# Between attention and the last experts: early counts in bf16, sums by TensorE, decay in a bank, filler products moved

## The chip, the cores and the metric

The kernel runs on the 8 cores of one Trainium2 chip. Each core computes one sequence of the batch to its end, and the eight share nothing while they run. The metric is the device time of the slowest core, in microseconds. Times are from a program that runs on all cores at once; the kernel before took 357.32 us (median of 3 runs, 357.12 to 358.37).

An engine is TensorE (PE in the profile, its weight loads PEld), VectorE (DVE), ScalarE (ACT), GpSimd (POOL) or SyncE (SP). PE writes to PSUM, which has eight banks of 128 x 512 float32 numbers; the other operands lie in SBUF.

## The reference

Two decoder layers over x of shape 8 x 256 x 128, each with three parts, all behind a norm and added to x:

```python
x = x + L0_attn(norm(x))            # a gated recurrence over 256 steps
x = x + L0_xattn(norm(x), ctx, ...) # 16 heads, softmax with a distance bias
x = x + L0_ffn(norm(x))             # 8 experts, 2 for a token, with a capacity
x = x + L1_attn(norm(x))            # linear attention: a decayed sum of k v
x = x + L1_xattn(norm(x), ctx, ...) # 4 heads, exponential gates over the steps
x = x + L1_ffn(norm(x))             # 8 experts, 2 for a token
```

The first expert part counts: a token is dropped by an expert that has had `capacity` tokens before it, in the order of all eight sequences.

```python
flat_e = k_idx.reshape(-1)
onehot = jax.nn.one_hot(flat_e, E, dtype=jnp.int32)
rank = jnp.take_along_axis(jnp.cumsum(onehot, axis=0) - 1, flat_e[:, None], axis=1)[:, 0]
keep = rank < capacity
...
combined = jnp.sum(pair_out.reshape(N, K, H) * k_probs[..., None], axis=1)
```

and the linear attention is, step by step, with a gate for each head and step:

```python
S = g_t[:, :, None, None] * S + k_t[..., :, None] * v_t[..., None, :]
y_t = jnp.einsum('bhi,bhij->bhj', q_t, S)
```

## The kernel before

A core's own sequence is its slot 0. For the counts it must know which experts the tokens of the other seven sequences choose, so it computes the recurrence and the softmax attention of all eight sequences (slots 0 to 7), and of the other seven only the router's logits. That part, called attention below, takes the first 262 us. Its four engines carry out lists of steps that are merged by due times (`together`, `course`): each step yields a number, and the one with the smallest number is written next into its engine's queue. So `rnn`, `proj`, `attention`, `outcome`, `own_route` and `first_moe` run side by side. What follows is in plain order: `combine`, `middle`, `tail`, `second_moe`, each function once for each engine. An engine's queue is carried out in order, and engines wait for each other on semaphores.

What follows attention, for slot 0 alone:

- `outcome(7)`, the last slot: ScalarE copies the weighted values out of their bank (L709), PE brings them to heads (L971), VectorE divides and sums (L1415 to L1438) and chooses two experts for each token (L1393 to L1403); `sel_other` (L1444) marks the choice where that sequence stands in front of the own one.
- `combine`: PE counts in float32, with a triangle (`earlier`) and with ones against `sel`, the own choice, `chosen`, the sum over slots 1 to 6 made by GpSimd (L579), and `sel_other` of slot 7 (L1041 to L1053). VectorE compares with the capacity (L1508) and cuts the gates (L1509). Then ScalarE weighs experts 0 to 2 in place (L740) and GpSimd adds them (L593), while VectorE adds experts 3 to 7 to x (L1517, ten operations); L1521 adds both sums to `x_mid`.
- `middle`: the norm, with GpSimd's power for the root (L526) and PE's turn (L815); then linear attention. PE spreads keys and queries (L1071, L1079, selection matrices of float32), GpSimd multiplies keys by values (L604; VectorE the first, L1543), VectorE scans with the decay `gT` (L1546, L1554) and multiplies by the queries (L1560), PE folds back (L1087). Four rounds, i from 0 to 3. After a second norm come the gates of the fourth part: two scans over the steps (L1579, L1581), PE spreads the row maxima over the partitions (L1136, `mrow`), ScalarE takes exponents, GpSimd cuts the triangle, VectorE multiplies (L1594), PE weighs (L1141 to L1143, 24 rows).
- `tail`: the norm of the heads; its `hvar_ready` (L1632) is what PE's last filler waits for.
- `second_moe`: PE bound, up and down products of eight experts (L1170, L1001).

`keep_clock(n)` (L810) issues n products of 128 x 256 zeros into bank 6, which nobody reads: fillers that keep PE busy. A float32 product is two rows of the profile.

The lines that the change touches most:

```python
KEY_BANKS, QUERY_BANKS = (3, 4, 0, 1), (5, 6, 2, 5)
...
link(nc.vector.tensor_scalar(gT, gT, 0.5, 0.5, ALU.mult, ALU.add))
...
pe.wait_ge(hvar_ready.sem, 1)
keep_clock(7)
```

Of the kernel before, what the change touches and what calls it, by code (L numbers as in the profile page):

```python
# [21 lines left out]
P = 128  # L22
# [48 lines left out]
LATER_PACK = (("earlier", (P,)), ("ones", (P,)), ("lower", (NE, NE)), ("pick", (HD, P)), ("w_l", (4, D)), ("wg_raw", (H,)),  # L71
# [37 lines left out]
def decoder(nc, a, out):  # L109
    with ExitStack() as ctx:  # L110
# [25 lines left out]
        later_pack, (earlier, ones, lower, pick, w_l, wg_raw, bg_l, b_up, gk_raw, onw) = packed("later_pack", LATER_PACK)  # L136
# [87 lines left out]
        sel_other = sb("sel_other", [P, NT, NE])  # L224
        chosen = sb("chosen", [P, NT, NE])
# [12 lines left out]
        gT = scratch(7, S)  # L238
        kv = scratch(8, 2, 2, S)
# [34 lines left out]
        later_done = ctx.enter_context(nc.semaphore("later_done"))  # L274
        fold_psum = ctx.enter_context(nc.semaphore("fold_psum"))
# [63 lines left out]
        weighed_sum = sig("weighed_sum", ACT_EXPERTS - 1)  # L339
# [65 lines left out]
        KEY_BANKS, QUERY_BANKS = (3, 4, 0, 1), (5, 6, 2, 5)  # L405
# [9 lines left out]
        def course(rnn, proj, attention, outcome, own_route, first_moe, combine, middle, tail, second_moe):  # L415
# [3 lines left out]
                         *[outcome(k) for k in slots], own_route(), first_moe())  # L419
# [89 lines left out]
        def _(pool):  # L509
# [289 lines left out]
        def _(pe):  # L799
# [229 lines left out]

            def combine():  # L1030

                pe.wait_ge(later_in, 16 * LATER_LOADS)
                pe.wait_ge(own_choice.sem, 1)

                pe.wait_ge(scaled_ready.sem, SLOTS - 1)

                def ranks(n):
                    return bank[ROUTE][:, S + n * NE:S + (n + 1) * NE]


                nc.tensor.matmul(ranks(0), earlier[:], sel[:, 0], start=True, stop=False, skip_group_check=True)  # L1041
                for n in range(1, NT):
                    nc.tensor.matmul(ranks(n), earlier[:], sel[:, n], start=False, stop=False, skip_group_check=True)
                    for m in range(n):
                        nc.tensor.matmul(ranks(n), ones[:], sel[:, m], start=False, stop=False, skip_group_check=True)
# [721 lines left out]
```

## Time and profile before

| | |
|---|---|
| median of 3 runs | 357.32 us (357.12 to 358.37) |
| profiled execution | 359.26 us |
| span of its slowest core, core 7 | 357.2 us |
| spans of the other cores | 353.4 to 356.7 us |
| granted TensorE clock of core 7, mean | 0.926 of full |
| busy, of the page's span of 356.4 us | PE 89%, DVE 67%, ACT 68%, POOL 20% |

The busy shares are means over parts that differ: in attention PE is busy nearly throughout, behind it the engines take turns. The chain of waits is followed back from the last instruction; each piece is an instruction, or the time in which an engine waited for nothing that the profile shows ("issue").

### The profile page before, as it was taken

The numbers are of one execution on the slowest core, as the hardware profiler recorded it, in microseconds if no ns is written. First come the engines' busy times: TensorE is split into PE (matmuls) and PEld (weight loads), VectorE is DVE, ScalarE is ACT, GpSimd is POOL, SyncE is SP. The second block draws the span as 40 slices with busy tenths as digits, with TensorE's granted clock in tenths as the row PEclk, the third lists the DMA queues.
The fourth block names the chain that finished last, engine by engine and source line by source line (L and its number), as shares of the span: only waits on it lengthen the run. The fifth ranks groups of instructions, "written<-read, shape, count | busy, mean of one in ns | idle before, by whom it ended". The sixth has DMA issues, their size and how long they took to land.

```text
span 356.4 us, 8323 instructions; the slowest of 8 cores (353.4 to 357.2 us)
## 1 busy us (share of the span) xinstructions
PE 315.8 (89%) x2788; PEld 253.2 (71%) x2788; DVE 240.5 (67%) x973; ACT 241.7 (68%) x559; POOL 72.0 (20%) x96
## 2 busy tenths in 40 slices
PE   4864598999999999999999999999979887878996
PEld 3643475787677877877877877788758665657996
DVE  4266468869989969979969877766736684454212
ACT  1573059999999899899899899988932304305351
POOL 4141231241350250241241140000002220120000
PEclk9688559999999999999999999999976999559999
DMA  7702707916727425506106016840300000000000
GB/s 210 236 18 71 162 4 164 291 46 162 172 60 158 127 59 135 150 26 148 25 24 153 20 34 157 241 121 2 118 4 0 0 0 2 0 0 0 4 0 15
DMA packets 26114, 29.56 MB, mean 83 GB/s; under 512 B 2764, under 2 KB 21460, under 8 KB 24792
## 3 DMA queue, kind: packets, MB, share of 16 engines
q1 hardware_dynamic: 26072, 29.03, 31.7%
q8 instruction: 22, 0.36, 0.4%
q14 instruction: 20, 0.16, 0.2%
HBM read 24.70 MB, written 4.33 MB: 81 GB/s over the span
## 4 chain that ended last, share of the span: by engine, by line
PE 60%; DVE 16%; ACT 9%; issue 8%; DMA 4%; POOL 1%; SPq 1%; DVEq 0%; ACTq 0%; POOLq 0%
PE bank L916 12%; PE bank L1001 8%; PE bank L938 8%; PE bank L836 6%; PE bank L897 5%; ACT prob L693 4%; PE bank L1170 4%; PE bank L1020 3%; DMA kr<-bounce_k 2%; PE bank L845 2%; PE bank L815 2%; PE bank L810 2%; DVE mix L1274 2%; ACT pT L680 1%; DVE n_rnn_xn L1229 1%
## 5 line engine op out<-in xcount | busy, mean ns | idle before, releaser
L693 ACT ACTIVATE prob<-mix,mneg 128x256 f32<-128x256 f32 x256 | 120.4, 512 | 7.4 <-DVE mneg L1378 7.3
L1378 DVE CUSTOM_DVE_ANT_0 mix<-bank,nb 128x256 f32<-128x256 f32 x256 | 97.3, 419 | 21.3 <-PE bank L897 14.9
L916 PE MATMUL bank<-rnn_pack,prob 128*128 128x128 f32 x512 | 81.2, 281 | 0.1
L680 ACT COPY pT<-bank 128x512 f32<-128x512 f32 x112 | 65.1, 581 | 4.9 <-PE bank L916 4.4
L916 PEld LDWEIGHTS bank<-rnn_pack,prob 128*128 128x128 f32 x512 | 57.4, 142 | 14.8 <-issue 11.8
L897 PE MATMUL bank<-kr,qr 72*128 72x256 bf16 x256 | 50.1, 279 | 2.5 <-DMA kr<-bounce_k 2.3
L938 PE MATMUL bank<-pT,v_pad 128*32 128x128 f32 x1024 | 41.2, 278 | 3.1 <-ACT pT L680 3.0
L938 PEld LDWEIGHTS bank<-pT,v_pad 128*32 128x32 f32 x1024 | 24.3, 109 | 18.7 <-issue 10.6
L836 PE MATMUL bank<-n_rnn_xnT,rnn_pack 128*128 128x256 f32 x96 | 31.6, 440 | 1.8 <-ACT n_rnn_xnT L635 0.9
L897 PEld LDWEIGHTS bank<-kr,qr 72*128 72x128 bf16 x256 | 25.2, 101 | 9.6 <-DMA kr<-bounce_k 2.7
L1001 PE MATMUL bank<-w_down,hid 128*128 128x128 f32 x256 | 31.2, 276 | 0.0
L1001 PEld LDWEIGHTS bank<-w_down,hid 128*128 128x128 f32 x256 | 30.2, 192 | 0.7 <-issue 0.3
L810 PE MATMUL bank<-idle_zeros 128*128 128x256 f32 x78 | 24.3, 474 | 3.9 <-DVE mstat L1632 2.7
L649 ACT ACTIVATE mix<-bank,b_rnn_half 128x256 f32<-128x256 f32 x48 | 21.0, 477 | 8.6 <-PE bank L836 8.6
L810 PEld LDWEIGHTS bank<-idle_zeros 128*128 128x128 f32 x78 | 18.6, 247 | 7.6 <-DVE mstat L1632 2.8
L836 PEld LDWEIGHTS bank<-n_rnn_xnT,rnn_pack 128*128 128x128 f32 x96 | 18.4, 222 | 5.3 <-ACT mix L649 1.9
L1378 DVE DVE_READ_ACCUMULATOR2_ANT mneg<- 128x1 f32 x256 | 21.4, 84 | 0.0
L792 ACT ACTIVATE hid<-bank,later_pack 128x256 f32<-128x256 f32 x32 | 13.1, 475 | 11.9 <-PE bank L1170 11.7
L635 ACT COPY n_rnn_xnT<-bank 128x256 f32<-128x256 f32 x10 | 3.8, 380 | 22.2 <-PE bank L815 22.2
L1659 DVE SCALAR_TENSOR_TENSOR x_e<-bank,gate,x_e 128x128 f32<-128x128 f32 x16 | 4.9, 346 | 20.2 <-PE bank L1001 20.2
L559 POOL TENSOR_TENSOR mix<-mix,qk_p 128x512 f32<-128x512 f32 x7 | 8.1, 1160 | 48.0 <-DVE qk_p L1326 48.0
L845 PE MATMUL bank<-rnn_pack,mix 128*128 128x128 f32 x64 | 10.0, 303 | 8.2 <-DVE mix L1285 8.2
(251 smaller groups left out, 475.2 us busy)
## 6 DMA issues: line engine op xcount, KB each, us to landing
qr<-bounce_q SPq DMA_DIRECT2D x24, 192.0 KB
kr<-bounce_k SPq DMA_DIRECT2D x24, 192.0 KB
w_up<-in_w_up SPq DMA_DIRECT2D x8, 512.0 KB, 8.0
w_down<-in_w_down SPq DMA_DIRECT2D x8, 512.0 KB, 10.4
nb<-in_dist SPq DMA_DIRECT2D x8, 256.0 KB, 6.5
bounce_q<-qk_p SPq DMA_DIRECT2D x8, 192.0 KB, 2.6
bounce_k<-qk_p SPq DMA_DIRECT2D x8, 192.0 KB, 3.0
later_pack<-in_later_pack SPq DMA_DIRECT2D x1, 1028.5 KB
```

Source lines behind the costliest of these rows:

```text
L649: last = nc.scalar.activation(dst[:, e], gate_bank(k, g)[:, e * S:(e + 1) * S], ACT.Tanh, bias=b_rnn_half[:, g * EH + e:g * EH + e + 1], s ...
L680: nc.scalar.copy(pT[:, unit % PT_RING], bank[TURN + unit % 2][:]).then_inc(pT_act.sem, 1)
L693: last = nc.scalar.activation(prob[:, unit % PROB_RING, j], sc[:, unit % SC_RING, j], ACT.Exp, scale=-1.0, bias=mneg[:, k % 2, col:col + 1])
L810: nc.tensor.matmul(bank[idle][:, 0:S], idle_zeros[:, 0:P], idle_zeros[:], start=True, stop=True)
L836: last = nc.tensor.matmul(gate_bank(k, g)[:, half(e)], w_rnn[:, c * P:(c + 1) * P], n_rnn.xnT[:], start=True, stop=True)
L845: last = nc.tensor.matmul(bank[RNN][:, tok(n)], hT[:, e, tok(n)], wd_rnn[:, e], start=(e == 0), stop=(e == EH - 1))
L897: last = nc.tensor.matmul(bank[SCORE + unit % 2][:, half(j)], qr[:, k % 2, h, tok(qt)], kr[:, k % 2, h, :], start=True, stop=True)
L916: last = nc.tensor.transpose(bank[TURN + unit % 2][:, tok(NT * j + kt)], prob[:, unit % PROB_RING, j, tok(kt)], ident[:])
L938: last = nc.tensor.matmul(bank[VALUE][g * GROUP:(g + 1) * GROUP, to:to + P], window, pT[:, unit % PT_RING, tok(NT * j + kt)], start=first, ...
L1001: last = nc.tensor.matmul(to[:, tok(n)], hid[:, e % HID_RING, c, tok(n)], w_down[:, e, c], start=(c == 0), stop=(c == FC - 1))
L1170: last = nc.tensor.matmul(bank[2 * (e % 2) + c2][:, half(c)], w_up[:, e, f:f + P], n_moe.xnT[:], start=True, stop=True)
L1378: last = nc.vector.tensor_tensor_reduce(sc[:, unit % SC_RING, j], bank[SCORE + unit % 2][:, j * S:(j + 1) * S], nb[:, k, qt], 1.0, BIG, AL ...
```

## The change

- The triangle and the ones are one array, `earlier_and_ones`, copied once to bf16 (`counting`); the choices `sel_own`, `sel_other` and `chosen` are bf16 too. `known_ranks` issues the counts of the own sequence and of slots 1 to 6 ahead of L971, with one filler product behind them. Only the counts of slot 7 stand in `combine`. Both token tiles are counted in one product of 16 columns. The counts go to bank 0 (`RNN`) instead of bank 2.
- Eight filler products stand in front of the wait for slot 7's choice.
- The comparison with the capacity and the cut of the gates are one operation; the half that stood in it goes into the gates, earlier.
- The three weighed experts are summed by PE with the identity, in bank 1 (`PROJ`), behind one filler product; GpSimd's additions go.
- The decay is written to bank 0 (`decay_l`), and the scans read it there; so the third round of keys takes bank 3, and waits for `kv_ready`.
- The filler behind `qk` has ten products instead of five; in the tail five stand ahead of the wait for `hvar_ready` and nine behind it, instead of seven behind.

```diff
+        sel_own = sb("sel_own", [P, NT, NE], BF16)
+        sel_other = sb("sel_other", [P, NT, NE], BF16)
+        chosen = sb("chosen", [P, NT, NE], BF16)
+        counting = sb("counting", [P, 2, P], BF16)
+        decay_l = bank[0][:, 0:S]
-        KEY_BANKS, QUERY_BANKS = (3, 4, 0, 1), (5, 6, 2, 5)
+        KEY_BANKS, QUERY_BANKS = (3, 4, 3, 1), (5, 6, 2, 5)
...
             def combine():                                   # GpSimd
-                for e in range(1, ACT_EXPERTS):
-                    pool.wait_ge(expert_weighed.sem, e + 1)
-                    if e >= 2:
-                        pool.wait_ge(weighed_sum.sem, e - 1)
-                    nc.gpsimd.tensor_tensor(y_exp[:, 0], y_exp[:, 0], y_exp[:, e], ALU.add).then_inc(weighed_sum.sem, 1)
+                pass
...
+            def known_ranks():                               # TensorE
+                yield out_at(SLOTS - 1, 0.05)
+                pe.wait_ge(counting_set, 1)
+                pe.wait_ge(own_choice.sem, 2)
+                pe.wait_ge(hid_ready[0].sem, 2 * NE)
+                nc.tensor.matmul(ranks(0, 1), counting[:, 0], sel_own[:, 0], start=True, stop=False, skip_group_check=True)
+                for n in range(1, NT):
+                    nc.tensor.matmul(ranks(n, n + 1), counting[:, 0], sel_own[:, n], start=False, stop=False, skip_group_check=True)
+                    for m in range(n):
+                        nc.tensor.matmul(ranks(n, n + 1), counting[:, 1], sel_own[:, m], start=False, stop=False, skip_group_check=True)
+                pe.wait_ge(choice_added.sem, SLOTS - 2)
+                for m in range(NT):
+                    nc.tensor.matmul(ranks(0, NT), counting[:, 1], every(chosen[:, m]), start=False, stop=False, skip_group_check=True)
+                keep_clock(1)
...
             def combine():                                   # TensorE
+                keep_clock(8)
                 pe.wait_ge(choice_made.sem, SLOTS - 1)
+                for m in range(NT):
+                    last = nc.tensor.matmul(ranks(0, NT), counting[:, 1], every(sel_other[:, m]), start=False, stop=m == NT - 1,
+                                            skip_group_check=True)
                 last.then_inc(rank_psum.sem, 1)
+                pe.wait_ge(expert_weighed.sem, 1)
+                keep_clock(1)
+                for e in range(ACT_EXPERTS):
+                    pe.wait_ge(expert_weighed.sem, e + 1)
+                    last = nc.tensor.matmul(bank[PROJ][:, 0:S], ident[:], y_exp[:, e].rearrange("p n d -> p (n d)"),
+                                            start=e == 0, stop=e == ACT_EXPERTS - 1)
+                last.then_inc(weighed_sum.sem, 1)
...
                 def spread_k(i):
+                    if i == 2:
+                        pe.wait_ge(kv_ready.sem, 1)
...
-                keep_clock(5)
+                keep_clock(10)
...
             def tail():
+                keep_clock(5)
                 pe.wait_ge(hvar_ready.sem, 1)
-                keep_clock(7)
+                keep_clock(9)
...
                 nc.vector.tensor_scalar(sel[:], cnt[:], TOPK - 0.5, None, ALU.is_lt).then_inc(own_choice.sem, 1)
+                nc.vector.tensor_scalar(sel_own[:], cnt[:], TOPK - 0.5, None, ALU.is_lt).then_inc(own_choice.sem, 1)
...
+                nc.vector.tensor_copy(counting[:], earlier_and_ones[:]).then_inc(counting_set, 1)
...
-                link(nc.vector.tensor_scalar(cnt[:], ranks, CAPACITY - 0.5, 0.5, ALU.is_lt, ALU.mult))
-                nc.vector.tensor_tensor(gate[:], gate[:], cnt[:], ALU.mult).then_inc(gates_cut.sem, 1)
+                nc.vector.scalar_tensor_tensor(gate[:], ranks, CAPACITY - 0.5, gate[:], ALU.is_lt, ALU.mult).then_inc(gates_cut.sem, 1)
...
-                link(nc.vector.tensor_tensor(x_mid[:], x_e0[:], y_exp[:, 0], ALU.add))
+                link(nc.vector.tensor_tensor(x_mid[:], tiles(bank[PROJ][:, 0:S]), x_e0[:], ALU.add))
...
-                link(nc.vector.tensor_scalar(gT, gT, 0.5, 0.5, ALU.mult, ALU.add))
+                link(nc.vector.tensor_scalar(decay_l, gT, 0.5, 0.5, ALU.mult, ALU.add))
...
-                        last = nc.vector.tensor_tensor_scan(st[:, i % 2, r], gT, kv[:, i % 2, r], 0.0, ALU.mult, ALU.add)
+                        last = nc.vector.tensor_tensor_scan(st[:, i % 2, r], decay_l, kv[:, i % 2, r], 0.0, ALU.mult, ALU.add)
```

PE's queue from the last weighting of attention (L938) to the turn of the next norm (L815), before (a row stands for one product here; `idle_zeros` are the fillers):

```order
L938 MATMUL bank<-pT,v_pad 32x128 x7
L971 MATMUL bank<-spot_wowr,value 128x108 [waits scaled_ready,value_ready]
L971 MATMUL bank<-spot_wowr,value 128x36
L971 MATMUL bank<-spot_wowr,value 128x108
L971 MATMUL bank<-spot_wowr,value 128x36
L1041 MATMUL bank<-sel,later_pack 128x8 [waits scaled_ready,own_choice,later_in]
L1043 MATMUL bank<-sel,later_pack 128x8
L1045 MATMUL bank<-sel,later_pack 128x8
L1049 MATMUL bank<-chosen,later_pack 128x8 [waits choice_added]
L1049 MATMUL bank<-chosen,later_pack 128x8 x3
L1053 MATMUL bank<-sel_other,later_pack 128x8 [waits choice_made]
L1053 MATMUL bank<-sel_other,later_pack 128x8 x3
```

The same place of PE's queue now, from the early counts to the sum of the weighed experts:

```order
L1042 MATMUL bank<-sel_own,counting 128x8 [waits hid_ready0,own_choice,counting_set]
L1044 MATMUL bank<-sel_own,counting 128x8
L1046 MATMUL bank<-sel_own,counting 128x8
L1049 MATMUL bank<-chosen,counting 128x16 [waits choice_added]
L1049 MATMUL bank<-chosen,counting 128x16
L810 MATMUL bank<-idle_zeros 128x256
L971 MATMUL bank<-spot_wowr,value 128x108 [waits scaled_ready,value_ready]
...
L810 MATMUL bank<-idle_zeros 128x256 x8
L1057 MATMUL bank<-sel_other,counting 128x16 [waits choice_made]
L1057 MATMUL bank<-sel_other,counting 128x16
L810 MATMUL bank<-idle_zeros 128x256 [waits expert_weighed]
L1064 MATMUL bank<-y_exp,rnn_pack 128x256 [waits expert_weighed] x3
```

Eleven products of counting stood behind L971; five smaller ones now stand ahead of it and two behind it, with nine fillers around them, and one filler and three sums follow. In both kernels a filler of nine products and the turn L815 come next.

PE's queue at the end of the weighting and in the tail, before:

```order
L1141 MATMUL bank<-ctx_tok,mix 128x33 [waits c_ready]
L1142 MATMUL bank<-ctx_tok,mix 128x33
L1143 MATMUL bank<-ctx_tok,mix 128x33
L810 MATMUL bank<-idle_zeros 128x256 [waits hvar_ready]
L810 MATMUL bank<-idle_zeros 128x256 x6
L815 MATMUL bank<-rnn_pack,n_moe_xn 128x128 [waits xn_ready5]
```

and now, where the weighting's lines are L1155 to L1157:

```order
L1155 MATMUL bank<-ctx_tok,mix 128x33 [waits c_ready]
L1156 MATMUL bank<-ctx_tok,mix 128x33
L1157 MATMUL bank<-ctx_tok,mix 128x33
L810 MATMUL bank<-idle_zeros 128x256 x5
L810 MATMUL bank<-idle_zeros 128x256 [waits hvar_ready]
L810 MATMUL bank<-idle_zeros 128x256 x8
```

Five fillers have come in front of the wait for `hvar_ready` and two more behind it. On VectorE two operations are added during attention (the bf16 copy of the own choice and that of `earlier_and_ones`) and one goes in `combine`; otherwise its order, like ScalarE's, is as before. GpSimd loses its two additions.

## Rows read from the trace of the kernel before

**Rows 1.** Windows of core 7 (stretch, length, busy time and instructions by engine, PEclk).

```profile
263.70:273.80 10.10, 9.10 (x35) 8.27 (x35) 6.62 (x21) 1.86 (x6) 1.70 (x2) 0.50 0.01 2
273.95:304.50 30.55, 23.64 (x129) 18.36 (x128) 20.14 (x45) 7.37 (x13) 5.67 (x5) 1.00 0.00 1
304.60:321.60 17.00, 13.88 (x46) 11.05 (x45) 7.76 (x27) 2.81 (x9) 4.07 (x6) 0.50 0.00 0
...
308.70:314.05 5.35, 5.33 (x24) 5.19 (x24) 1.66 (x3) 0.95 (x4) 0.81 (x2) 0.50 0.00 0
```

**Rows 2.** Chain of waits after attention (start us, us, what).

```profile
268.44 1.72 PE bank L1053 x8
...
274.29 0.44 DVE x_mid L1521
```

**Rows 3.** Chain of waits in the last experts.

```profile
330.69 1.73 PE bank L1170 x8
```

**Rows 4.** Timeline around the counts (start us, us, engine, line, operation, idle before).

```profile
262.98 1.33 PE L971 MATMUL bank<-spot_wowr,value 128*128 128x108 f32 x8 [0.69 <-ACT value L709]
265.31 0.57 PE L1041 MATMUL bank<-sel,later_pack 128*128 128x8 f32 x2 [1.00 <-DVE head_logit L1419]
...
267.44 0.23 DVE L1444 TENSOR_SCALAR sel_other<-cnt,att_pack 128x16 f32<-128x16 f32 x1
...
270.00 4.32 PE L810 MATMUL bank<-idle_zeros 128*128 128x256 f32 x10
...
277.33 0.44 PE L815 MATMUL bank<-rnn_pack,n_rnn_xn 128*128 128x128 f32 x2 [1.28 <-DVE n_rnn_xn L1229]
```

**Rows 5.** Timeline of the weighed experts.

```profile
270.60 1.86 ACT L740 ACTIVATE y_exp<-y_exp,gate 128x128 f32<-128x128 f32 x6 [7.67 <-DVE gate L1509]
...
270.61 1.66 DVE L1517 SCALAR_TENSOR_TENSOR x_e<-y_exp,gate,x_e 128x128 f32<-128x128 f32 x6
...
271.96 1.89 POOL L593 TENSOR_TENSOR y_exp<-y_exp 128x256 f32<-128x256 f32 x2 [13.82 <-ACT y_exp L740]
```

**Rows 6.** Groups by shape, VectorE, 262 to 323 (count, busy us, mean ns).

```profile
L1534 DVE TENSOR_SCALAR mix<-bank 128x256 f32<-128x256 f32 x2 | 0.8, 425 | 1.7 <-PE bank L1066 1.7
...
L1564 DVE TENSOR_TENSOR x_lin<-bank,x_mid 128x256 f32<-128x256 f32 x1 | 0.4, 425 | 1.2 <-PE bank L1087 1.2
L1639 DVE TENSOR_TENSOR mix<-mix,mstat 128x256 f32<-128x256 f32 x1 | 0.4, 425 | 1.1 <-POOL mstat L620 1.1
...
L1546 DVE TENSOR_SCALAR mix<-mix 128x256 f32<-128x256 f32 x1 | 0.3, 285 | 0.0
```

**Rows 7.** Chain of waits from the row maxima to the last turn.

```profile
304.23 1.67 PE bank L1136 x4
...
316.70 5.73 PE bank L810 x14
322.44 0.23 PE bank L815 x2
```

**Rows 8.** Timeline of linear attention, GpSimd and VectorE.

```profile
283.11 1.74 POOL L604 TENSOR_TENSOR mix<-mix 128x512 f32<-128x512 f32 x1 [6.47 <-ACT mix L760]
...
283.82 0.69 DVE L1560 TENSOR_TENSOR mix<-bank,mix 128x512 f32<-128x512 f32 x1
...
284.88 1.75 DVE L1554 TENSOR_TENSOR_SCAN mix<-mix 128x256 f32<-128x256 f32 x1 [0.37 <-POOL mix L604]
...
287.39 1.26 POOL L604 TENSOR_TENSOR mix<-mix 128x512 f32<-128x512 f32 x1 [1.30 <-ACT mix L760]
```

**Rows 9.** Chain of waits in linear attention.

```profile
289.82 0.25 DVE mix L1560
...
290.43 1.27 DVE mix L1554 x2
...
292.47 1.17 PE bank L1087 x8
```

**Rows 10.** Timeline of the filler behind the fourth part's first products.

```profile
299.51 2.43 PE L810 MATMUL bank<-idle_zeros 128*128 128x256 f32 x10
```

More of the change, by code:

```diff
@@ L135, in decoder @@
                    dscale, bv_row, bo_row) = packed("att_pack", ATT_PACK)
-        later_pack, (earlier, ones, lower, pick, w_l, wg_raw, bg_l, b_up, gk_raw, onw) = packed("later_pack", LATER_PACK)
+        later_pack, (earlier_and_ones, lower, pick, w_l, wg_raw, bg_l, b_up, gk_raw, onw) = packed("later_pack", LATER_PACK)
         row = sb("row", [MH, MH, P])
@@ L413, in head_at, with course @@
             return 0.70 + 0.05 * h
-        def course(rnn, proj, attention, outcome, own_route, first_moe, combine, middle, tail, second_moe):
+        def course(rnn, proj, attention, outcome, own_route, first_moe, combine, middle, tail, second_moe, known_ranks=tuple):
             slots = range(SLOTS)
             side_by_side(*[rnn(k) for k in slots], *[proj(k) for k in slots], attention(),
-                         *[outcome(k) for k in slots], own_route(), first_moe())
+                         *[outcome(k) for k in slots], own_route(), first_moe(), iter(known_ranks()))
             combine()
@@ L1028, in first_moe, with ranks @@
                     down(0, e, moe_bank(e, bank[PROJ])[:, half(e % 2)])
-            def combine():
[L1032 to L1045, printed above, removed]
-                pe.wait_ge(choice_added.sem, SLOTS - 2)
-                for n in range(NT):
-                    for m in range(NT):
-                        nc.tensor.matmul(ranks(n), ones[:], chosen[:, m], start=False, stop=False, skip_group_check=True)
+            def ranks(n0, n1):
+                return bank[RNN][:, n0 * NE:n1 * NE]
@@ L1050, in combine @@
+            def combine():
+                keep_clock(8)
                 pe.wait_ge(choice_made.sem, SLOTS - 1)
-                for n in range(NT):
-                    for m in range(NT):
-                        last = nc.tensor.matmul(ranks(n), ones[:], sel_other[:, m], start=False, stop=m == NT - 1, skip_group_check=True)
+                for m in range(NT):
+                    last = nc.tensor.matmul(ranks(0, NT), counting[:, 1], every(sel_other[:, m]), start=False, stop=m == NT - 1,
+                                            skip_group_check=True)
@@ L1189, in second_moe @@
                         up(e + 2)
-            course(rnn, proj, attention, outcome, own_route, first_moe, combine, middle, tail, second_moe)
+            course(rnn, proj, attention, outcome, own_route, first_moe, combine, middle, tail, second_moe, known_ranks)
         @block.vector
@@ L1709, in _layout @@
         "center": eye - np.full((P, P), 1.0 / D, np.float32),
[L1710 to L1711 removed]
+        "earlier_and_ones": put(np.stack([np.triu(np.ones((P, P), np.float32), 1), np.ones((P, P), np.float32)], 1)),
         "lower": put(np.broadcast_to(np.tril(np.ones((NE, NE), np.float32), -1), (P, NE, NE))),
```

27 lines of the change are left out of this document (13 added, 14 removed).

## The prediction

> **What bounds the kernel now.** I read the windows first (which level the TensorE clock had when), then the chain of waits from the end of attention to the end, then the timeline around each changed line, and last the groups by shape for prices. After attention a core's work is one series: PE, VectorE, ScalarE and GpSimd wait for each other, so a microsecond taken from the chain is taken from the end. The windows show two stretches at the lower of the clock's two levels (0.50 is 1.2 GHz, 1.00 is 2.4 GHz), 263.7 to 273.8 and 304.6 to 321.6, with 1.00 between them [rows 1]. In the first of them stand the counts of the router, which end at 270.16, and ten VectorE additions, which end at 274.27 [rows 2]; in the second the row maxima, the 24 rows of the weighting and a filler. All times are those of core 7, the slowest; the profiled execution took 359.26 us for its span of 357.2, and stands 1.94 above the median of 357.32. I work out a difference, and take it off the profiled time and the median alike.
>
> Prices. A float32 product of 256 columns is two PE rows. Eight such rows took 1.73 at 1.00, 0.216 each [rows 3]; ten took 4.32 in the first low stretch, 0.43 each [rows 4].
>
> **The counts.** The last eight rows of counting end at 270.16, though the choice that they wait for is made at 267.44 + 0.23 = 267.67 [rows 2, 4]: PE was still busy with counts that could have been made before. After the change two bf16 rows wait for the choice. No row shows a bf16 product of this shape; the eight float32 rows took 1.72 at 0.50, so a row costs at most 0.22, and at least nothing. I take 0.35 for both with their start: the counts stand at 268.02. From 270.16 to 270.61 VectorE has two small operations, of which one stays: 0.22. The weighing starts at 268.24 instead of 270.61: **2.37 saved**.
>
> What may stand in the way is PE's queue. Five early bf16 rows and one product of zeros come behind the last weighting of attention, in front of L971; they fall into 0.69 us in which PE waits for ScalarE's copy [rows 4], so I cost them at nothing; without that cover, at the lower level, they are 5 x 0.22 + 2 x 0.43 = 2.0. Then eight products of zeros (16 rows) stand between L971, which ends at 264.31, and the rows that wait for the choice. At 1.00 they take 3.46 and end at 267.77 or a little earlier: about the choice. At 0.50 they take 6.9 and end at 271.2. I take the higher level: the two pauses of PE around the fall, 0.69 and 1.00, are what the zeros fill, and a pause of 1.28 behind a filler, in front of 277.33, did not make the clock fall [rows 1, 4].
>
> **The weighed experts.** VectorE's additions take 3.66, from 270.61 to 274.27. The first six take 1.66; GpSimd's two additions begin at 271.96 and last 1.89, and the rest of the ten is slow just there [rows 2, 5]. Four more at the pace of the six are 4 x 0.27, ten 2.74: **0.92 saved** without GpSimd. PE's three products with the identity follow ScalarE's weighing, which ends 1.86 after its start [rows 5]; with 0.05 to be told and 0.43 for the last product that is 2.34, hidden by VectorE's 2.74. Were that cover gone, each product would cost 0.43. The last addition reads a bank instead of SBUF: L1564, a bank and SBUF, took 425 ns; L1639, SBUF alone, 425 [rows 6]. So x_mid is 2.37 + 0.92 = 3.29 earlier.
>
> Here a rule speaks against the change. The Trainium skill (VectorE: DVE Perf Modes, The TRN2 errata) gives VectorE 62 cycles more for a PSUM source than for an SBUF one. By it some six operations on the path would each be 0.065 later, an estimate of 0.4 in all, and the sum would be 0.4 smaller; the two rows of 425 ns show no such surcharge.
>
> **The filler before the next turn.** It has 18 rows, starts at 270.00 now and has run out 1.28 before the turn [rows 4]. After the change it starts behind the third product, at 268.24 + 2.34 = 270.58, and ends at 270.58 + 18 x 0.216 = 274.47. The normalised rows are there at 277.3 - 3.29 = 274.0, so the filler is 0.5 late. A turn right behind a filler took 0.23 [rows 7], one after a pause 0.44 [rows 4]; so 0.26 of the 3.29 is lost, and **3.03 remain** at the next norm.
>
> **Linear attention.** A scan pair takes 1.27 [rows 9], yet one scan alone took 1.75 while GpSimd multiplied, and GpSimd's first product 1.74 instead of the 1.26 of its last [rows 8]. VectorE's product at 283.82, which reads one operand from a bank, took 0.69 under that same GpSimd product [rows 8]; without one the next operation follows such a product after 0.61 (289.82 to 290.43 [rows 9]), so it was hardly slowed. With the decay in a bank I expect the scans to behave like it. The decay itself takes 285 ns now (L1546); with a bank I give it the 425 of L1534, the nearest row [rows 6]: +0.14. Then, in today's times: the first product stands at 283.96, and a scan follows 0.61 after a product's start: 284.57, where GpSimd is ready at 283.11 + 1.26 = 284.37. The next scans are 1.27 + 0.02 + 0.61 = 1.90 apart: 286.47 and 288.37. GpSimd's third product begins at 287.39 as now, since its input comes from PE's unchanged order, and ends at 288.65 [rows 8]; so the last scan starts at 288.70. From the last scan to the last fold it is 292.47 - 290.43 = 2.04 [rows 9]: 290.74 instead of 292.47, **1.73 saved**. Next in line there is PE with its folds and spreads, some 0.4 earlier. If the scans gain nothing it is -0.14; a scan that reads a bank as L1534 does would be up to 0.14 longer, 0.6 on the path. Sum at the second norm: 4.76.
>
> **The filler of ten and the tail.** The filler from 299.51 took 2.43 for ten rows [rows 10]; ten more end it at 301.94 + 2.16 = 304.1, still in front of the row maxima at 304.23. Four rows there took 1.67, since the clock fell at 304.6 [rows 1, 7]; at 1.00 they are 4 x 0.216: 0.8 saved. The weighting's 24 rows took 5.35 at 0.50 [rows 1]; at 1.00, with eight such rows in 1.17 [rows 9], a step of 0.11, they are 2.7. Whether the level holds there no row shows. The fall came 2.7 after the filler (301.94 to 304.6); the same delay puts it at 306.8, in front of the first weighting, and nothing more is saved. Near bound 0.8, far bound 0.8 + 2.7 = 3.5. Behind it now stand 10 + 18 rows of zeros instead of 14. If the level comes back 4.98 after the filler's start as it did (316.70 [rows 7] to about 321.7 [rows 1]), 11.6 rows run at 0.43 and 16.4 at 0.216, 8.5 us, against 8.4 now from the weighting's end (314.05) to the turn (322.44): no loss. All 28 at 0.43 would be 12.0: 3.6 lost. I take **1.0 saved**, close to the near bound, whose row is the nearer one.
>
> **Attention.** VectorE gets two more small operations, at most 0.43 each by L1534's price; PE's and ScalarE's orders are as before. I cost them at nothing, as VectorE is busy for 67% of the span and PE for 89%; 0.5 at most.
>
> Sum: 3.03 + 1.73 + 1.0 = 5.8; 359.26 becomes 353.46, and the median **351.5**.
>
> **Rivals.** (a) The clock holds through the weighting too: 2.7 more, and 0.3 from a last filler that no longer overruns: 348.5. For it: twenty filler rows close in front. Against: PE has nothing to do between the row maxima and the first weighting. 15 in 100. (b) The clock falls at L971 all the same. It came back 3.9 after the start of a filler (270.00 to 273.9 [rows 1, 4]): nine rows of zeros at 0.43, seven at 0.216, the counts at 270.2: of the 2.37 nothing is left but 0.2, 353.7; with all 16 rows low, 355. For it: on this core the fall comes at 263.7, when the zeros have only begun. 17 in 100. (c) The scans stay as slow beside GpSimd: 5.8 - 1.87, 353.4. Against: the product at 283.82. 8 in 100. (d) Slower: the zeros hold PE up at the lower level. Thirty-four rows of zeros stand in front of the first turn behind L971; each at 0.43 makes that turn 0.21 later, and from 27 rows on the whole 5.8 is eaten. All of them low: counts at 271.5, the next filler from 274.1 to 281.8, the turn 4.5 later than now, and nothing won behind it: 361.5. Against: the clock rose in both fillers of the low stretches. 5 in 100. The forecast: 52 in 100, its own range 350.4 to 352.6. 3 in 100 are left for a change whose gain attention's altered VectorE order swallows, 357.
>
> **How the numbers follow.** The range of 349.0 to 354.6 holds the forecast, (c), nearly all of (b) and a part of (a). 0.5% (1.8 us) is about what a measurement of this kernel can tell from no change. Faster by more than that: the forecast, (a), (c) and most of (b), 0.90. Within it: the rest of (b) and the last case, 0.05. Slower: (d), 0.05.
>
> **What would show it.** The clock at 1.00 from 263 to 274, the counts' last row within 0.5 of the choice, ten additions in 2.7, scans of one length throughout, the row maxima's four rows in 0.9, and the filler before the first turn ending 0.5 after the normalised rows. The forecast is wrong if the clock falls at L971, if a scan of over 1 us is left, or if the end of the weighting is no nearer to its filler.

## The result, and the profile of the changed kernel

The changed kernel took **352.41 us** (median of four runs, 351.78 to 353.25) against 357.76 for the kernel before in the same series (357.12 to 358.37): a ratio of 0.9852, 95% interval 0.9822 to 0.9882, a gain of 5.35. On a second chip the ratio was 0.9836 (0.9803 to 0.9870). The profiled execution took 351.78 with a span of 350.0 on core 3, the slowest. The two profiled executions lie 7.5 apart, more than the medians; what they differ by ahead of the changed stretch is told below.

All times "after attention" are worked out alike: the end of a row on the timeline of a core, less the end of that core's last weighting of attention (L938). For the slowest core of before that end is 262.28, for that of after 261.22.

The windows come first (core 3 of after; the columns are those of [rows 1]).

```profile
262.60:272.70 10.10, 9.11 (x46) 7.77 (x46) 7.90 (x29) 1.86 (x6) 0.72 (x1) 1.00 0.01 2
272.90:301.70 28.80, 25.70 (x141) 20.33 (x139) 16.79 (x38) 8.93 (x19) 4.93 (x5) 1.00 0.00 1
301.90:312.00 10.10, 9.73 (x35) 8.83 (x36) 5.15 (x17) 0.94 (x4) 2.77 (x4) 0.50 0.00 0
302.27:307.40 5.13, 5.13 (x24) 5.13 (x25) 1.66 (x3) 0.57 (x2) 0.81 (x2) 0.50 0.00 0
```

The first low stretch of [rows 1] is gone, on all eight cores. The second is shorter, 10.1 instead of 17.0, yet it still covers the weighting: 24 rows of PE at 0.50. (On cores 1, 2 and 7 the clock falls later, inside the weighting, whose rows take 4.4 to 4.8 there instead of 5.3.)

The timeline of the counts, which answers to [rows 4]:

```profile
261.15 0.18 PE L1042 MATMUL bank<-sel_own,counting 128*128 128x8 bf16 x1
261.24 0.19 PE L1049 MATMUL bank<-chosen,counting 128*128 128x16 bf16 x2
261.29 0.68 PE L810 MATMUL bank<-idle_zeros 128*128 128x256 f32 x2
261.92 1.08 PE L971 MATMUL bank<-spot_wowr,value 128*128 128x108 f32 x8
262.83 3.70 PE L810 MATMUL bank<-idle_zeros 128*128 128x256 f32 x16
266.12 0.23 DVE L1459 TENSOR_SCALAR sel_other<-cnt,att_pack 128x16 bf16<-128x16 f32 x1
266.42 0.21 PE L1057 MATMUL bank<-sel_other,counting 128*128 128x16 bf16 x2
266.66 0.17 DVE L1525 SCALAR_TENSOR_TENSOR gate<-bank,gate 128x16 f32<-128x16 f32 x1 [0.30 <-PE bank L1057]
266.87 1.86 ACT L740 ACTIVATE y_exp<-y_exp,gate 128x128 f32<-128x128 f32 x6 [5.01 <-DVE gate L1525]
266.87 2.71 DVE L1533 SCALAR_TENSOR_TENSOR x_e<-y_exp,gate,x_e 128x128 f32<-128x128 f32 x10
268.15 1.46 PE L1064 MATMUL bank<-y_exp,rnn_pack 128*128 128x256 f32 x6
269.72 0.42 DVE L1537 TENSOR_TENSOR x_mid<-bank,x_e 128x256 f32<-128x256 f32 x1
...
272.10 0.60 DVE L1244 TENSOR_SCALAR n_rnn_xn<-x_mid,n_rnn_mv,n_rnn_rstd 128x128 f32<-128x128 f32 x2 [0.84 <-POOL n_rnn_rstd L530]
```

PE's pauses of 0.69 and 1.00 are filled, the early bf16 rows lie under ScalarE's copy, the sixteen rows of zeros are over as the choice comes (266.35), and weighing starts 0.52 behind it. Ten additions take 2.71 instead of 3.66.

The chain of waits from there, which answers to [rows 7, 9] (start, length, what):

```profile
269.61 3.88 PE bank L810 x18
273.50 0.23 PE bank L815 x2
...
284.67 1.28 DVE mix L1570 x2
...
286.72 1.17 PE bank L1101 x8
...
298.49 1.10 PE bank L1150 x4
...
307.60 8.40 PE bank L810 x28
316.00 0.23 PE bank L815 x2
```

The filler of nine now stands on the chain itself: the normalised rows were written by 272.70, and PE was done with the filler at 273.50, 0.80 later. The tail's filler is on it too, as it was.

Linear attention, GpSimd and VectorE ([rows 8] of before):

```profile
278.14 0.42 DVE L1562 TENSOR_SCALAR bank<-mix 128x256 f32<-128x256 f32 x1
278.60 1.27 DVE L1570 TENSOR_TENSOR_SCAN mix<-bank,mix 128x256 f32<-128x256 f32 x2
279.06 1.27 POOL L604 TENSOR_TENSOR mix<-mix 128x512 f32<-128x512 f32 x1 [6.99 <-ACT mix L760]
280.51 1.26 DVE L1570 TENSOR_TENSOR_SCAN mix<-bank,mix 128x256 f32<-128x256 f32 x2
283.37 1.27 POOL L604 TENSOR_TENSOR mix<-mix 128x512 f32<-128x512 f32 x1 [1.38 <-ACT mix L760]
284.67 1.27 DVE L1570 TENSOR_TENSOR_SCAN mix<-bank,mix 128x256 f32<-128x256 f32 x2 [0.28 <-POOL mix L604]
```

No scan is slow any more, nor is GpSimd's first product, which took 1.74; the last scan waits for GpSimd's third product.

This table sets every kernel of this study beside each other: ratio to the kernel before, timed on the same chip, and, after attention, the end of x_mid, of x_lin (x behind the linear attention) and of the second router logits, those of the last experts (mean of the eight cores of the profiled execution, in brackets the earliest and the latest). From the logits to the end it is 32.7 in after and 32.9 in before.

| kernel | time, us | ratio (95%) | x_mid | x_lin | second logits |
|---|---|---|---|---|---|
| before | 357.76 | 1 | 12.04 (11.63–12.53) | 31.41 (31.01–31.90) | 61.06 (60.65–61.59) |
| changed | 352.41 | 0.9852 (.9822–.9882) | 8.92 | 27.12 | 55.68 (54.94–56.19) |
| changed, second chip | 353.63 | 0.9836 (.9803–.9870) | 8.92 | 27.12 | 55.53 (54.76–56.00) |
| without the nine zeros | 355.35 | 0.9878 (.9829–.9927) | 10.78 (10.71–11.02) | 29.70 | 58.33 (56.63–58.69) |
| decay in SBUF | 354.90 | 0.9869 (.9826–.9913) | 8.92 | 28.81 | 57.29 (56.55–57.90) |
| idle additions | 354.04 | 0.9848 (.9797–.9898) | 9.79 | 27.47 | 56.12 (55.15–56.66) |
| before, with zeros | 362.62 | 1.0095 (1.0069–1.0122) | 13.87 (12.20–15.55) | 34.43 | 63.91 (63.34–64.77) |
| old tail fillers | 355.37 | 0.9899 (.9864–.9935) | 8.92 | 27.12 | 56.51 (55.90–56.96) |
| three more zeros | 354.74 | 0.9885 (.9858–.9913) | 8.92 | 27.12 | 55.83 (53.42–57.96) |
| three, and one a head | 355.80 | 0.9891 (.9841–.9940) | 8.92 | 27.12 | 55.45 (54.72–60.42) |
| seven for nine | 351.98 | 0.9814 (.9791–.9838) | 8.92 | 26.60 | 55.17 (54.14–55.76) |
| seven, second chip | 354.51 | 0.9845 (.9795–.9896) | 8.92 | 26.60 | 54.91 (54.14–55.73) |
| seven, one amid | 357.13 | 0.9944 (.9924–.9965) | 8.92 | 26.61 | 57.67 (54.84–61.75) |
| seven, two amid | 353.81 | 0.9842 (.9812–.9872) | 8.92 | 26.60 | 56.12 (55.25–60.53) |

In some executions two neighbouring cores show a granted clock of 0.81 through the last experts and take some 5 us longer; the medians of the old tail and of the seven on the second chip hold such executions, so these two are judged by their logits, which come before it.

The columns repeat within 0.02 from core to core where the clock is the same, so they tell parts of 0.3 us from each other, which the times do not.

### The profile page after: what moved, and what is told of

Read it like the earlier page. It is cut to its first block, busy times and chain, and to the rows that moved or that the text cites. A ratio compares the mean times of both kernels' runs of the same rounds, so it can differ in the third digit from the quotient of the medians.

```text
span 350.0 us, 8391 instructions; the slowest of 8 cores (347.8 to 350.0 us)
## 1 busy us (share of the span) xinstructions
PE 316.4 (90%) x2823; PEld 255.3 (73%) x2823; DVE 238.1 (68%) x974; ACT 241.8 (69%) x559; POOL 69.6 (20%) x94
## 4 chain that ended last, share of the span: by engine, by line
PE 63%; DVE 13%; ACT 9%; issue 7%; DMA 4%; POOL 1%; SPq 1%; DVEq 0%; ACTq 0%; POOLq 0%
PE bank L916 12%; PE bank L1001 8%; PE bank L938 8%; PE bank L836 6%; PE bank L897 5%; PE bank L810 5%; ACT prob L693 4%; PE bank L1185 4%; PE bank L1020 3%; DMA kr<-bounce_k 2%; PE bank L845 2%; PE bank L815 2%; DVE mix L1393 2%; DVE mix L1289 2%; DVE mix L1295 1%
## 5 line engine op out<-in xcount | busy, mean ns | idle before, releaser
L938 PE MATMUL bank<-pT,v_pad 128*32 128x128 f32 x1024 | 41.2, 278 | 3.1 <-ACT pT L680 3.0
L938 PEld LDWEIGHTS bank<-pT,v_pad 128*32 128x32 f32 x1024 | 24.3, 109 | 18.7 <-issue 10.6
L810 PE MATMUL bank<-idle_zeros 128*128 128x256 f32 x122 | 32.7, 424 | 2.2 <-POOL phalf L517 1.3
L810 PEld LDWEIGHTS bank<-idle_zeros 128*128 128x128 f32 x122 | 25.8, 217 | 6.5 <-POOL phalf L517 1.3
```

Source lines behind the costliest of these rows:

```text
L810: nc.tensor.matmul(bank[idle][:, 0:S], idle_zeros[:, 0:P], idle_zeros[:], start=True, stop=True)
L938: last = nc.tensor.matmul(bank[VALUE][g * GROUP:(g + 1) * GROUP, to:to + P], window, pT[:, unit % PT_RING, tok(NT * j + kt)], start=first, ...
```

## The experiments

**Without the nine products of zeros around L971.**

```diff
-                keep_clock(1)          # end of known_ranks
-                keep_clock(8)          # start of combine
```

> The changed kernel without the nine products of zeros around L971 (one ahead of it, eight behind it); the early counts, the bf16 rows and the filler ahead of the sums stay. Theory A (the zeros hold the clock up, and most of what the early counts give hangs on that): the granted clock falls to 0.50 about 2 us after the last weighting of attention, on most of the eight cores. L971 takes 1.33 again instead of 1.08. The two late bf16 rows take 0.44 at most, so the choice is still told early; but the one filler and the six rows of the sums take 0.43 each, from 0.62 after ScalarE's start: 0.62 + 0.87 + 2.6 = 4.1, where VectorE's ten additions take 2.7, so x_mid comes 0.4 + 1.4 = 1.8 later. The filler of nine starts that late and half of it runs at the lower level: the turn 3 to 4 us later. Time 355.4 to 356.4. Theory B (the early issue and bf16 do it all, the zeros are cover for nothing): the clock stays at 1.00 or its fall costs nothing, 352.1 to 352.7. Theory C (the zeros stand in the way): faster than 352.0, with the late rows right behind the choice and the choice no later.

On all eight cores the clock fell between 1.3 and 5.0 after attention. Core 3, window and timeline:

```profile
263.60:273.70 10.10, 5.70 (x17) 4.50 (x17) 7.10 (x26) 1.86 (x6) 0.00 (x0) 0.51 0.01 2
```

```profile
262.79 1.08 PE L971 MATMUL bank<-spot_wowr,value 128*128 128x108 f32 x8 [0.48 <-ACT value L709]
267.75 2.72 DVE L1531 SCALAR_TENSOR_TENSOR x_e<-y_exp,gate,x_e 128x128 f32<-128x128 f32 x10
269.51 2.77 PE L1062 MATMUL bank<-y_exp,rnn_pack 128*128 128x256 f32 x6
272.38 0.42 DVE L1535 TENSOR_TENSOR x_mid<-bank,x_e 128x256 f32<-128x256 f32 x1 [1.92 <-PE bank L1062]
```

As theory A had it in the main: weighing starts as early as in the changed kernel on six cores, but the sums take 2.77 instead of 1.46 and x_mid waits 1.92 for them. It comes 1.86 later, x_lin 2.58 (A had the turn 3 to 4 later), the logits 2.65. A's 1.33 for L971 was wrong on these six, where the clock fell only behind it; on cores 2 and 7 it fell in front of it, L971 took 1.30 and 1.39, and weighing started 0.22 and 0.32 later. So the early bf16 counts save their time without the zeros, and the zeros keep the sums and the filler from taking it back. What the early issue gives without bf16, or bf16 without it, no run shows.

**The decay in SBUF again.**

```diff
-        decay_l = bank[0][:, 0:S]
+        decay_l = gT
```

> The changed kernel with the decay written to and read from SBUF again; banks and order of the products stay as changed. Theory A (the scans and GpSimd's products slow each other when both have their operands in SBUF; the bank parts them): a scan beside a GpSimd product takes 1.75 for one instead of 0.64, GpSimd's first products 1.74 instead of 1.27, x_lin 1.5 to 1.9 later after the end of attention than in the changed kernel, time 353.9 to 354.3. The decay itself takes 285 ns again instead of 425. Theory B (what made the scans shorter is that the three products of GpSimd now fall elsewhere, after the third round of keys was put into bank 3): scan pairs stay at 1.27, time 352.2 to 352.6. Theory C (half of each: only the scan that begins together with GpSimd's first product is slow): 0.5 to 1.1 later.

Core 6, timeline:

```profile
280.03 2.98 POOL L604 TENSOR_TENSOR mix<-mix 128x512 f32<-128x512 f32 x2 [6.99 <-ACT mix L760]
281.80 2.33 DVE L1570 TENSOR_TENSOR_SCAN mix<-mix 128x256 f32<-128x256 f32 x2 [0.37 <-POOL mix L604]
284.77 1.93 DVE L1570 TENSOR_TENSOR_SCAN mix<-mix 128x256 f32<-128x256 f32 x2
287.34 1.26 DVE L1570 TENSOR_TENSOR_SCAN mix<-mix 128x256 f32<-128x256 f32 x2
```

x_lin comes 1.69 later on every core, with banks and order as in the changed kernel: theory A. Scan pairs of 2.33 and 1.93 stand beside GpSimd's products, and the pair with none beside it takes 1.26. The Trainium skill (SBUF — State Buffer, Who interferes with whom) has it that a VectorE instruction with two inputs in SBUF contends with a GpSimd instruction that reads SBUF, and one with at most one SBUF input, outside the modes that use both ports, does not; these two kernels agree with it, 2.33 against 1.27.

**GpSimd's additions, for nobody.**

```diff
-                pass
+                for e in range(1, ACT_EXPERTS):
+                    pool.wait_ge(expert_weighed.sem, e + 1)
+                    nc.gpsimd.tensor_tensor(qs[:, 1, e - 1]..., y_exp[:, 0], y_exp[:, e], ALU.add)
```

> The changed kernel with GpSimd's two additions put back, into a place that nobody reads; the sum that VectorE waits for stays PE's. Theory A (the additions of GpSimd slow VectorE's ten while both run, nothing waits for them): the ten additions take 3.4 to 3.7 instead of 2.71, GpSimd's two 1.7 to 1.9, x_mid comes 0.7 to 0.95 later. Of that the turn sees less, since the filler of nine was 0.6 late for it: 0.2 to 0.5 later there, time 352.6 to 352.9. Theory B (the ten were long because VectorE waited for GpSimd's sum or for ScalarE): ten additions in 2.7, time 352.4, no change.

Core 6, timeline:

```profile
267.86 3.68 DVE L1535 SCALAR_TENSOR_TENSOR x_e<-y_exp,gate,x_e 128x128 f32<-128x128 f32 x10
269.21 1.65 POOL L595 TENSOR_TENSOR mix<-y_exp 128x256 f32<-128x256 f32 x2 [11.15 <-ACT y_exp L742]
```

Nothing waits for these additions, and the ten take 3.68, as before: theory A. x_mid is 0.87 later, x_lin 0.35 (the late filler hides the rest), the logits 0.44.

**The kernel before, with zeros alone.**

```diff
+                keep_clock(2)          # ahead of L971
...
+                keep_clock(5)          # between the known counts and the wait
                 pe.wait_ge(choice_made.sem, SLOTS - 1)
```

> The kernel before with zeros alone: two products ahead of L971 and five between the known counts and the wait for the choice; counts stay float32, in their old order and place. Theory A (of the 2.4 saved on the counts the greater part is the clock): the clock stays at 1.00 through the counts, L971 takes 1.08, the choice stands 0.3 earlier, and the last eight float32 rows take 0.11 each instead of 0.215 and follow the choice within 0.2: x_mid 1.6 to 2.1 earlier after the end of attention than before, time 355.6 to 356.2, if the level also holds in the pause of about 3 us behind the filler of nine; if it falls there, linear attention is at 0.50 and the time is over 357. Theory B (the early issue and bf16 are the greater part): x_mid at most 0.8 earlier, time 357.0 or above. The additions stay at 3.6, the scans and the tail are as before.

It was slower, by 0.95%. Theory B's bounds hold that (357.0 or above), but neither theory foresaw a loss. Core 5, timeline and window:

```profile
266.02 0.36 PE L1046 MATMUL bank<-sel,later_pack 128*128 128x8 f32 x2 [1.00 <-DVE head_logit L1425]
266.68 1.04 PE L1054 MATMUL bank<-chosen,later_pack 128*128 128x8 f32 x8
267.57 4.09 PE L810 MATMUL bank<-idle_zeros 128*128 128x256 f32 x10
271.50 0.95 PE L1059 MATMUL bank<-sel_other,later_pack 128*128 128x8 f32 x8
```

```profile
267.50:270.80 3.30, 3.30 (x10) 2.68 (x11) 0.80 (x3) 0.00 (x0) 0.00 (x0) 0.54 0.00 0
```

The choice stood by 268.37 (5.23 after the end of attention at 263.15), yet PE had to finish ten rows of zeros, most of them at 0.50, until 271.50. The clock fell on six cores, 4.0 to 5.0 after attention, behind a pause of 1.00 and the counts of eight columns; on the other two it fell later, in a pause of 3.19 behind the filler of nine. On those two the ten rows ran at 1.00, yet they ended 6.84 after attention, 1.6 behind the choice, and x_mid came at 12.20, where before it came at 11.63 to 12.53. So ten rows were too many in this place at either level. The run shows that zeros can make the kernel slower; what a filler short enough for the gap would give to the old counts, it does not show.

**The old fillers of the tail.**

```diff
-                keep_clock(10)
+                keep_clock(5)
...
-                keep_clock(5)          # tail, ahead of the wait
                 pe.wait_ge(hvar_ready.sem, 1)
-                keep_clock(9)
+                keep_clock(7)
```

> The changed kernel with the fillers of the fourth part as before: five products behind the fourth part's first products instead of ten, none ahead of the wait in the tail and seven behind it instead of five and nine. Theory A (the longer filler brings the fall of the clock nearer to the weighting, and the tail's fillers bring the rise nearer): the clock falls 2 to 3 us earlier, the row maxima's four rows take 1.67 instead of 1.10 and 1.13 for four and three, uT comes 0.6 to 0.7 later than the 38.9 after the end of attention; the weighting stays at 5.3, and the end comes 0.8 to 1.0 later: 353.2 to 353.4. Theory B (what the row maxima win is lost again to PE's queue in the tail): end within 0.3 of the changed kernel's, 352.1 to 352.7.

The clock falls 37.0 to 39.3 after attention, instead of 39.4 to 42.2, and stays low for 13.7 or 17.1. Where it falls first, the row maxima take 2.04 and 2.07, and uT (the result of the two scans, turned by PE, which ScalarE's next exponents wait for) comes 1.05 later than in the changed kernel; elsewhere uT is later by 0.12 at most. The logits are 0.83 later in the mean: theory A's sum, though not its 0.6 to 0.7 at uT on every core. The run undoes the filler of ten and the tail's fillers together, so it does not tell what each of them gives.

**Zeros to hold the clock through the weighting.** Four kernels, each with more zeros around the weighting than the one before it; the last two also have seven products instead of nine ahead of the first turn.

```diff
+                        keep_clock(1, 3)   # between the row maxima (amid; or 2)
...
+                keep_clock(3, 3)           # behind the row maxima
                 for h in range(MH):
                     yield head_at(h)
+                    if h > 0:
+                        keep_clock(1, 3)   # one a head
                     weigh_m(h)
...
-                keep_clock(5)
+                keep_clock(6)
                 pe.wait_ge(hvar_ready.sem, 1)
-                keep_clock(9)
+                keep_clock(12)             # 11 with one a head, 10 with some amid
```

> The changed kernel with three products of zeros more between the row maxima and the first head of the weighting, where PE had nothing to do for 1.4, and eighteen products in the tail (six and twelve) instead of fourteen. Theory A (the clock falls because PE pauses there; with the pause filled it holds through the weighting): 1.00 from the end of attention to 60 after it, the weighting's 24 rows in 2.6 to 3.0 instead of 5.35, bounded by VectorE's four products of 2.4, and the end 2.3 to 2.9 earlier: 349.5 to 350.1. Theory B (the weighting's products of 33 columns cannot hold the clock, whatever stands ahead of them): it falls 2 to 4 later than now, inside or behind the weighting; 0.5 to 1.5 earlier, if the tail's longer filler does not overrun at the lower level: 351 to 352.5. Theory C: the zeros come out late and push the weighting back, slower by 0.3 or more.

> The same as the kernel with three products more, and one product of zeros between each two heads of the weighting; seventeen in the tail (six and eleven). Theory A (the pause was the cause): the level holds as well without these, and they only cost PE's time: the weighting at 1.00 takes 2.6 + 3 x 0.43 = 3.9, the end 1.0 later than without them, 1.3 to 1.9 earlier than in the changed kernel: 350.5 to 351.1. Theory B (the weighting alone lets the clock fall): the level holds only here, the weighting takes 3.9 to 4.3, and this kernel is faster than the one with three products alone, at 350.5 to 351.1. If the level falls here too, the weighting takes 5.35 + 3 x 0.87 = 8.0 and the end comes 2 to 3 later than in the changed kernel.

> Seven products ahead of the first turn; one product of zeros between the first two and the last two heads of the row maxima, three behind them, one between each two heads of the weighting, and sixteen in the tail (six and ten). Theory A (what is missing on the cores whose clock still falls at 40.4 to 41 after the end of attention is work of PE among the row maxima): the level holds on all eight cores in most runs; the product costs 0.1 to 0.3 there, the logits stand 54.3 to 54.6 after the end of attention and the time is 1.0 to 1.3 under the changed kernel's on this chip. Theory B (the row maxima themselves, of four partitions, let the clock fall, whatever stands between them): one or more cores still fall at 40 to 41, and there the zeros run at 0.43: the logits at 58 to 60, and the time 2 to 4 above the changed kernel's.

> The same with two products between the heads of the row maxima. Theory A: the level holds on all cores in more of the runs than with one; the row maxima's second half is 0.5 to 0.6 later, the time 0.5 to 0.9 under the changed kernel's on this chip. Theory B: as with one product, cores fall all the same, 2 to 4 above the changed kernel.

With three products, windows of core 5 and of core 6 of one execution, the weighting and the tail's filler:

```profile
303.01:305.72 2.71, 2.71 (x26) 2.71 (x25) 1.67 (x3) 0.57 (x2) 0.81 (x2) 1.00 0.00 0
```

```profile
302.45:307.59 5.14, 5.14 (x25) 5.14 (x25) 1.67 (x3) 0.57 (x2) 0.81 (x2) 0.50 0.00 0
307.60:317.90 10.30, 10.30 (x37) 8.63 (x38) 5.52 (x22) 0.00 (x0) 2.44 (x2) 0.76 0.00 0
```

So the weighting at 1.00 takes 2.71 where it takes 5.14 at 0.50, and the logits come at 53.4, 2.2 earlier, as theory A had it, on three of the eight cores, and at 54.7 on a fourth, where the clock fell behind the weighting. On the others it fell 40.4 to 41.0 after attention, for 10.2, and with the tail's filler, now 36 rows, the logits came at 57.9. The slowest core decides. One product a head held the level on seven cores (logits 54.7); the eighth fell, and with zeros inside the low weighting it came to 60.4. With one product amid the row maxima four cores fell by the weighting, with two amid two. Four cores of each of these two kernels also fell 55.4 to 57.5 after attention, as the last experts began, for 3.4, and from the logits to the end they took 34.4 instead of 32.7. No kernel held the level on all cores of its profiled execution, none was shown to beat the changed kernel, and the one with one product amid was slower than it on the same chip, 0.9944 against 0.9836. Why a core falls and its neighbour doesn't, with the same instructions, stays open.

**Seven products instead of nine ahead of the first turn.**

```diff
-                keep_clock(9)
+                keep_clock(7)
                 turn(3, bank[7], k)
```

> The changed kernel with seven products of zeros instead of nine ahead of the first turn. Theory A (the filler that was 0.5 to 0.6 late cost 0.3 there): the filler ends 0.3 ahead of the normalised rows, and the turn's rows, the second norm and the end come 0.2 to 0.4 earlier than in the changed kernel (x_lin 26.7 to 26.9 after the end of attention instead of 27.1), 352.0 to 352.2. Theory B (a turn right behind a filler is quicker, and one behind a pause is slower by as much): x_lin at 27.1 within 0.1, no difference. If the clock falls in the pause it makes, linear attention is slower by 2 or more.

> The changed kernel once more, on the chip of the next three, so that they can be set against it. Both theories: x_mid 8.9, x_lin 27.1, the router's second logits 55 to 56 after the end of attention on every core, and on all cores a low stretch of 6.8 or 10.2 that begins between 39 and 42.5 after it. Time 352 to 353.6.

> Seven products ahead of the first turn, beside the changed kernel on one chip. Theory A (the lateness of the filler of nine cost 0.52, and all of it reaches the end): 0.4 to 0.7 under the changed kernel on this chip. Theory B (the difference of the other two chips' medians was scatter of attention): within 0.3 of it.

Core 3, timeline:

```profile
267.63 3.18 PE L810 MATMUL bank<-idle_zeros 128*128 128x256 f32 x14
270.28 0.60 DVE L1244 TENSOR_SCALAR n_rnn_xn<-x_mid,n_rnn_mv,n_rnn_rstd 128x128 f32<-128x128 f32 x2 [0.84 <-POOL n_rnn_rstd L530]
270.93 0.44 PE L815 MATMUL bank<-rnn_pack,n_rnn_xn 128*128 128x128 f32 x2
```

The turn starts with the rows, and x_lin comes 0.52 earlier on each of sixteen cores, more than either theory said; the logits 0.5 to 0.6. The changed kernel on the second chip repeats x_mid and x_lin; its logits (54.76 to 56.00) and its time (353.63) lie at the edge of what was expected. The times don't tell the two kernels apart: 0.9814 (0.9791 to 0.9838) on one chip, 0.9845 (0.9795 to 0.9896) on the other, where the changed kernel had 0.9836.

## Why the prediction came out, step by step

Predicted were 351.5 us and 5.8 saved; measured are 352.41 and 5.35. Of the 0.9 between the two times 0.44 is the kernel before, which took 357.76 in this series and 357.32 in the one the prediction started from. On the slowest cores of the two profiled executions the second logits come 61.44 and 56.07 after attention: 5.37 saved. The parts, by the prediction's steps:

- **Counts: 2.37 predicted, 2.68 measured** (weighing starts 8.33 and 5.65 after attention). The choice comes 0.26 earlier, as L971 takes 1.08 instead of 1.33; the prediction had left that out. From the choice to the weighing 0.52 stood for 0.57. The 2.68 is that of the slowest cores; on the four cores of before whose clock fell only behind L971 weighing started 7.52 after attention, and 1.87 was saved. The clock held on all cores: rival (b) did not occur.
- **Weighed experts: 0.92 predicted, 0.83 measured.** The ten additions save 0.95 and the idle additions show the cause, GpSimd beside them. The sum by PE was not quite hidden: it ends 2.74 after the weighing starts (269.61), where the prediction had 2.34, since PE's filler product and the six rows of the sums take longer than ScalarE's weighing; so x_mid starts 0.14 behind the last addition, 0.02 before. Without the zeros this cover is gone, and it costs 1.92.
- **The filler of nine: 0.26 predicted lost, 0.52 measured.** This step failed by its size. The filler ended 0.80 behind the normalised rows, not 0.5. The rows stood at 11.48 after attention where the prediction's numbers make 11.73, as the choice came earlier; the filler ended at 12.28 where they make 12.19, as it began behind the longer sums. The quicker turn did come: it took 0.23 behind the filler, against 0.44 and a start of 0.05 in the kernel with seven products. That gives back 0.26 of the 0.80, and the rest is near the 0.52 by which x_lin is earlier with seven.
- **Linear attention: 1.73 predicted, 1.69 measured**, by undoing it alone. The decay's 425 ns were 417, and the last scan waits for GpSimd's third product as foretold. Rival (c) is out.
- **Filler of ten and tail: 1.0 predicted, 0.69 measured on these cores** (x_lin to the second logits, 29.64 and 28.95). This term was over-sized. The four row maxima took 1.10 with the clock at 1.00, not 0.86 by 0.216 each: 0.57 saved instead of 0.8; the other 0.1 is the turn of u behind them (0.26 instead of 0.37). The weighting stayed at 0.50 as forecast, on three cores only in its later part, so rival (a) did not occur; the clock fell 2.2 to 5.0 behind the filler where 2.7 was taken, and from the weighting's end to the logits it is 9.69, as it was. Cores whose clock fell late win up to 1.1 more, the slowest do not.
- **Attention: nothing.** In these two executions attention ends at 261.40 and 260.65 in the mean of the cores; in the eleven other executions with the changed attention that mean lies between 260.6 and 261.7. A part of this size isn't told from scatter. Of the 2.1 by which the 7.5 between the profiled executions goes beyond 5.4, 1.07 is this end on the two slowest cores (262.28 and 261.22), 0.7 lies behind the logits (33.4 and 32.7) and the rest outside the spans.

The sum misses by 0.4: the counts and the experts together gave 0.2 more, the late filler took 0.26 more, the tail gave 0.3 less. That errors of both signs left so little is in part luck, and the measured gain has an interval of about 1.1 to either side. Rival (d), zeros that hold PE up at the lower level, did not occur in the changed kernel but is real: it held PE up on six cores of the kernel before with zeros, which was 0.95% slower, and it took back what the four attempts at the weighting won on other cores.

The price of a bank as source, which the prediction weighed against the Trainium skill (VectorE: DVE Perf Modes, The TRN2 errata), can be read again in after (groups by shape: count, busy, mean ns):

```profile
L1655 DVE TENSOR_TENSOR mix<-mix,mstat 128x256 f32<-128x256 f32 x1 | 0.4, 427 | 1.1 <-POOL mstat L620 1.1
L1537 DVE TENSOR_TENSOR x_mid<-bank,x_e 128x256 f32<-128x256 f32 x1 | 0.4, 425 | 0.1
```

The x_mid addition, which had both operands in SBUF before, takes 425 from a bank, 426 before from SBUF alone, and L1655 takes 427 from SBUF alone: the 62 cycles are not seen here, and the measurement decides.

## What to carry to other kernels

Where VectorE and GpSimd work side by side and one VectorE operand is small and lasting, put it into PSUM: here that alone was worth 1.69. Products of zeros can pay (2.65 at the logits for the nine around L971, which end as the choice comes) and can cost (0.95% in the kernel before, where they ended behind it). Work out when they end at either clock; count them against what stands behind them in PE's queue, and look at every core, since the slowest sets the time. When a change moves the start of a filler, its length has to be set anew: the one that ran out 1.28 before the turn in the old kernel was 0.80 late in the new one, and cost 0.52.

## What the runs showed of the hardware that was not expected

- GpSimd's two additions beside ten of VectorE's cost VectorE 0.97 with nobody waiting for it (3.68 against 2.71).
- At 1.00 a bf16 count of eight columns takes 0.03 of the chain behind the one ahead of it, and two late ones of sixteen take 0.11; the counts stand 0.29 after the choice, where the prediction had 0.35.
- With the same instructions the eight cores of one execution part: with three products more, the clock fell on four cores at 40.4 to 41.0 after attention for 10.2, on one at 44.4 for 3.4, and on three not before 86.3, near the end.
